# A graph attention layer on one core: a reordered front, and group 1 in the general step

## What was changed

Tile 2 of x is loaded by itself, by both load queues, ahead of tile 3. v of tile 0 of group 0 is computed in the front, ahead of M, with the turning of wq spread between its units. The halves of group 1 are turned before M is split, and those of group 2 inside the first softmax. GpSimd makes the differences of x's blocks first and the low parts of x after them. Group 1 uses the general step, with v by seven products; the special third step is gone on all engines, and of the second only small parts are left.

```diff
-        FANCY = 2
+        FANCY = 1
-        FIRST_UNITS = ((1, 0), (1, 1), (2, 0), (2, 1), (3, 0), (3, 1), (1, 2), (2, 2), (3, 2), (1, 3), (2, 3), (3, 3))
-        TURN_WQ_AFTER = (3, 2)
+        FIRST_UNITS = ((1, 0), (1, 1), (2, 0), (2, 1), (3, 0), (3, 1), (1, 2), (2, 2), (3, 2), (0, 0), (0, 1),
+                       (0, 2), (1, 3), (2, 3), (3, 3), (0, 3))
+        TURN_WQ_AFTER = {(0, 0): (0, 1), (0, 1): (2, 3)}
 ...
         def load_front(queue, quadrants):
-            load_tiles(queue, quadrants, 1, 1, x_tile1_loaded)
+            load_tile(queue, quadrants, 1)
             load_w(queue, quadrants, 0)
+            load_tile(queue, quadrants, 2)
 ...
             load_front(sp, (0, 1))
-            load_tiles(sp, range(C), 2, 3, x_tiles23_loaded)
+            load_tile(sp, range(C), 3)
 ...  (tensor)
-            idle_products(16)
+            idle_products(14)
 ...
+            def first_logits():
+                pe.wait_ge(m_kept, H)
+                for c in range(C):
+                    pe.wait_ge(first_z_low, c + 1)
+                    for r in range(R):
+                        rows = slice(r * P, (r + 1) * P)
+                        nc.tensor.matmul(raw_logits[:, r], zT[:, c, HIGH, rows], xT[:, 0, c, :, rows],
+                                         start=(c == 0 and r % H == 0), stop=False, skip_group_check=True)
+                        mm = nc.tensor.matmul(raw_logits[:, r, HIGH], zT[:, c, LOW, rows], xT[:, 0, c, HIGH, rows],
+                                              start=False, stop=(c == C - 1), skip_group_check=True)
+                mm.then_inc(logits_ready, 1)
 ...
             def first_step():
+                pe.wait_ge(v_low, R)
                 for i in range(C):
-                    if i > 0:
-                        pe.wait_ge(v_low, i)
 ...
-                pe.wait_ge(first_z_low, 1)
-                v_tile(0, 0, FIRST_V_BANK)
-                logits_of(0, 0, first=True)
+                first_logits()
 ...  (the end of a step: group 1 too now has what groups 2 and up had)
-                if not second:
-                    v_product(g, slot, 1)
-                    ...
-                    return
-                pe.wait_ge(z_added, 3 * (g - 1) + 1)
-                v_tile(slot, 0)
-                logits_of(g, slot)
-                v_tile(slot, 1)
-                v_tile(slot, 2)
-                v_tile(slot, 3)
+                v_product(g, slot, 1)
+                pe.wait_ge(residual_added, R * g)
+                v_product(g, slot, 5)
+                ...
 ...  (vector)
             turn_tile(1)
             tile_part(1, 0)
             w_part(0)
             w_part(1)
-            turn_tile(2, x_tiles23_loaded)
-            turn_tile(3, x_tiles23_loaded)
+            turn_tile(2)
             tile_part(2, 1)
+            turn_tile(3)
             tile_part(3, 2)
             turn_wk(0)
-            turn_tile(0, x_tile0_loaded)
+            turn_tile(0)
+            tile_part(0, 3)
             add_w()
 ...
             wk_part(3)
-            tile_part(0, 3)
+            turn_half(0, 0, True)
+            turn_half(0, 1, True)
+            v_part(0, FIRST_TILES[3], 3)
             for j in range(C - 1):
                 m_part(j)
 ...
             def first_step():
                 for k in range(H):
                     add_m(k)
-                for k in range(H):
-                    m_sums_part(k)
-                turn_half(0, 0, True)
                 first_z_part(0)
-                turn_half(0, 1, True)
+                m_sums_part(0)
                 for i in range(1, C - 1):
                     first_z_part(i)
                 w_sum_part(2)
                 first_z_part(C - 1)
                 turn_links(0, 0, 0)
+                m_sums_part(1)
                 w_sum_part(3)
-                v_part(0, FIRST_TILES[3], 3)
                 fold_and_mask(0)
                 subtract_max(0)
+                turn_half(1, 0)
                 softmax(0, True)
+                turn_half(1, 1)
                 blocks_part(0)
 ...  (gpsimd)
-                if first:
-                    for i in (0, 1, 2):
-                        add_t(g + 1, i, first)
-                    for i in T_ORDER[0:3]:
-                        t_part(g + 1, i)
-                    add_t(g + 1, 3, first)
-                    t_part(g + 1, 3)
-                    return
+                if first:
+                    pool.wait_ge(turned, halves_before(1) + 2)
                     for i in range(R):
                         add_t(g + 1, i, first)
+                    turn_lows()
                     for i in T_ORDER:
                         t_part(g + 1, i)
 ...
```

More of the change, by code:

```diff
@@ L108, in gnn_layer @@
         adj_loaded = [sem("adj_loaded0"), sem("adj_loaded1")]
-        x_tile1_loaded, x_tiles23_loaded, x_tile0_loaded = sem("x_tile1_loaded"), sem("x_tiles23_loaded"), sem("x_tile0_loaded")
+        x_tile_loaded = [sem(f"x_tile_loaded{r}") for r in range(R)]
         w_loaded = [sem(f"w_loaded{h}") for h in range(2)]
@@ L211, in plain_v_before @@
         def plain_v_before(g):
-            return 2 * R if g == G - 1 else R * g
+            return FANCY * R if g == G - 1 else R * g
         def w_rows_of(c, s):
@@ L244, in gnn_layer, with load_tile @@
                    raw_logits[:, 2:4].rearrange("p r s n -> p (r s n)"), attended[0][:], attended[1][:]]
-        def load_tiles(queue, quadrants, first, last, loaded):
-            blocks_of = slice(first * C, (last + 1) * C)
+        def load_tile(queue, quadrants, r):
+            blocks_of = slice(r * C, (r + 1) * C)
             for q in quadrants:
-                queue.dma_start(x_quads[q * Q:(q + 1) * Q, blocks_of], x_cols[0, q, :, blocks_of]).then_inc(loaded, 16)
+                queue.dma_start(x_quads[q * Q:(q + 1) * Q, blocks_of], x_cols[0, q, :, blocks_of]).then_inc(x_tile_loaded[r], 16)
         def load_w(queue, quadrants, h):
@@ L271, in steps @@
             step(1, 0, 1, second=True)
-            step(2, 1, 0, third=True)
+            step(2, 1, 0)
             step(3, 1, 1)
@@ L320, in _ @@
             load_front(sp, (0, 1))
-            load_tiles(sp, range(C), 2, 3, x_tiles23_loaded)
+            load_tile(sp, range(C), 3)
             load_w(sp, range(C), 1)
             load_quads(wk_quads[:, 0:C], wk_cols[0], wk_loaded[0])
-            load_tiles(sp, range(C), 0, 0, x_tile0_loaded)
+            load_tile(sp, range(C), 0)
             for h in range(2):
@@ L388, in z_product, with v_tile @@
                 mm.then_inc(z_done, 1)
-            def v_tile(slot, r, banks=V_BANK):
-                split_product(two_rows(product[banks[r]][:]), lambda c, s: xT[:, slot, c, s, r * P:(r + 1) * P],
+            def v_tile(slot, r):
+                split_product(two_rows(product[V_BANK[r]][:]), lambda c, s: xT[:, slot, c, s, r * P:(r + 1) * P],
                               w_rows_of).then_inc(v_ready, 1)
@@ L405, in v_product, with logits_of @@
                 mm.then_inc(v_done, 1)
-            def logits_of(g, slot, first=False, tiles=range(R)):
+            def first_logits():
[9 more added lines that the diff above has]
+                mm.then_inc(logits_ready, 1)
+            def logits_of(g, slot, tiles=range(R)):
                 for r in tiles:
[L409 to L413, removed]
+                    if r % H == 0:
                         pe.wait_ge(z_low, 2 * (g - 1) + r // H + 1)
@@ L474, in _ @@
             pe.wait_ge(blocks_cleared, 1)
-            idle_products(16)
+            idle_products(14)
             for r, c in FIRST_UNITS:
                 if c == 0:
-                    pe.wait_ge(tile_low, r)
+                    pe.wait_ge(tile_low, FIRST_TILES.index(r) + 1)
                 if c < H:
@@ L486, in _ @@
                     mm.then_inc(v_ready, 1)
-                if (r, c) == TURN_WQ_AFTER:
+                if (r, c) in TURN_WQ_AFTER:
                     pe.wait_ge(identity_ready, 2)
-                    for j in range(C):
+                    for j in TURN_WQ_AFTER[r, c]:
                         turn_wq(j)
@@ L495, in _ @@
                               lambda c, s: wqT[:, c, s, :]).then_inc(m_ready, 1)
-            pe.wait_ge(tile_low, R)
             def first_left(c, i, s):
@@ L512, in first_step, with step @@
                     mm.then_inc(first_z_ready, 1)
-                pe.wait_ge(first_z_low, 1)
-                v_tile(0, 0, FIRST_V_BANK)
-                logits_of(0, 0, first=True)
-            def step(g, half, slot, first=False, second=False, third=False, last=False):
+                first_logits()
+            def step(g, half, slot, first=False, second=False, last=False):
                 if first:
@@ L521, in step @@
                 pe.wait_ge(turned_low, halves_before(g) + 2)
-                plain = second or third
-                if plain:
-                    pe.wait_ge(v_low, R if second else R * g - R + 2)
                 z_product(g, slot, 1)
-                if not plain:
```

(151 more changed lines are left out.)

## What the kernel has to compute

```python
output = x @ weight; q = x @ wq; k = x @ wk              # x: 128 x 64 x 512, float32
alpha  = einsum('bno,bmo->bnm', q, k)
alpha  = softmax(maximum(alpha, 0) * (adj != 0), axis=1)
y      = layernorm(x + einsum('bnm,bmo->bno', alpha, output))
```

## Where the time went without the edit

| | before |
|---|---|
| time, median of 3 runs | 462.17 us (462.02 to 462.31) |
| the profiled execution | 462.2 us, span 460.2 us |
| TensorE (PE) busy | 449.6 us, 98% |
| VectorE (DVE) busy | 336.9 us, 73% |
| ScalarE (ACT) busy | 263.1 us, 57% |
| GpSimd (POOL) busy | 327.2 us, 71% |
| chain that ended last | PE 92%, POOL 3%, SP queue 2%, DMA 1% |

### One profiled run, no edit

One profiled execution on the slowest core, in us unless ns is written; L12 is line 12 of the kernel. 1 busy time (PEld: TensorE's weight loads), 2 busy tenths in 40 slices (PEclk: granted clock), 3 DMA queues, 4 the chain that ended last, 5 costly groups with the idle time before them and its releaser, 6 DMA issues.

```text
span 460.2 us, 9293 instructions
## 1 busy us (share of the span) xinstructions
PE 449.6 (98%) x3343; PEld 429.3 (93%) x3343; DVE 336.9 (73%) x618; ACT 263.1 (57%) x443; POOL 327.2 (71%) x292
## 2 busy tenths in 40 slices
PE   7999999999999999999999999999999999999994
PEld 5788998999999999999999999999999999999983
DVE  4889798767768677676877677677667767765676
ACT  4645444766573746657374756648375664837352
POOL 1203979788879697787959778796977878797213
PEclk9999999999999999999999999999999999999998
DMA  8943341586270736427082633608173450502204
GB/s 203 249 119 78 107 90 27 144 220 209 49 230 10 189 100 147 139 61 218 6 213 72 177 108 76 205 5 240 44 182 103 89 195 1 180 4 93 91 1 183
DMA packets 72806, 55.88 MB, mean 121 GB/s; under 512 B 20560, under 2 KB 55376, under 8 KB 72784
## 3 DMA queue, kind: packets, MB, share of 16 engines
q1 hardware_dynamic: 72336, 55.20, 43.6%
q10 hardware_dynamic: 448, 0.39, 0.3%
HBM read 38.80 MB, written 16.78 MB: 121 GB/s over the span
## 4 chain that ended last, share of the span: by engine, by line
PE 92%; POOL 3%; SPq 2%; DMA 1%; DVE 0%; ACT 0%; issue 0%; POOLq 0%; DVEq 0%
PE product L366 60%; PE attended L366 9%; PE attended L456 9%; PE raw_logits L419 9%; PE raw_logits L421 3%; DMA x_sb<-in_L_gnn_wq 1%; PE raw_logits L366 1%; POOL xT L1259 1%; SPq L249 1%; POOL t_raw L1306 1%; SPq L253 1%; SPq L286 0%; PE attended L439 0%; POOL t_split L1310 0%; PE attended L464 0%
## 5 line engine op out<-in xcount | busy, mean ns | idle before, releaser
L1259 POOL TENSOR_TENSOR xT<-halfT,xT 128x1024 fp32r<-128x1024 f32 x30 | 72.1, 2430 | 62.1 <-ACT xT L602 62.1
L366 PE MATMUL product<-w_split,xT 128*128 128x256 f32 (+1 forms) x624 | 98.1, 307 | 1.2 <-DVE xT L865 1.2
L1310 POOL TENSOR_TENSOR t_split<-t_raw,t_split 128x512 fp32r<-128x512 f32 x60 | 77.2, 1299 | 29.1 <-ACT t_split L660 29.1
L366 PEld LDWEIGHTS product<-w_split,xT 128*128 128x128 f32 x624 | 86.1, 190 | 6.9 <-DVE xT L865 1.6
L366 PE MATMUL product<-t_split,m_split 128*128 128x256 f32 x720 | 91.2, 283 | 0.5 <-POOL t_split L1310 0.5
L366 PEld LDWEIGHTS product<-t_split,m_split 128*128 128x128 f32 x720 | 89.4, 192 | 1.9 <-issue 0.6
L366 PE MATMUL product<-xT,m_split 128*128 128x256 f32 (+1 forms) x588 | 80.7, 292 | 0.0
L366 PEld LDWEIGHTS product<-xT,m_split 128*128 128x128 f32 x588 | 76.9, 191 | 3.2
L981 DVE TENSOR_TENSOR x_sb<-attended,x_sb 128x512 f32<-128x512 f32 x60 | 39.7, 683 | 34.2 <-PE attended L456 34.0
L419 PE MATMUL raw_logits<-xT,zT 128*128 128x256 f32 x256 | 61.0, 329 | 0.0
L421 PE MATMUL raw_logits<-xT,zT 128*128 128x128 f32 x256 | 57.0, 223 | 0.0
(11 more groups left out here) (106 smaller groups left out, 722.7 us busy)
## 6 DMA issues: line engine op xcount, KB each, us to landing
x_sb<-in_x SPq DMA_DIRECT2D x16, 1024.0 KB, 5.0
x_quads<-in_x SPq DMA_DIRECT2D x60, 256.0 KB, 4.5
out<-x_sb SPq DMA_DIRECT2D x15, 1024.0 KB, 4.5
adj_sb<-in_adj SPq DMA_DIRECT2D x128, 16.0 KB, 1.8
t_raw<-in_L_gnn_wk SPq DMA_DIRECT2D x16, 64.0 KB, 3.7
x_sb<-in_L_gnn_wq SPq DMA_DIRECT2D x2, 512.0 KB, 5.7
out<-x_sb SPq DMA_DIRECT2D x4, 256.0 KB, 2.0
x_sb<-in_L_gnn_weight SPq DMA_DIRECT2D x6, 128.0 KB, 4.0
```

The source lines that it names most:

```text
L366: mm = nc.tensor.matmul(bank, stationary(c, s), moving(c, t), start=(starts and c == 0 and s == t), stop=(c == last and s == LOW), skip_gr ...
L1259: nc.gpsimd.tensor_tensor(xT[:, slot, h * H:(h + 1) * H, LOW, :], halfT[:, h], xT[:, slot, h * H:(h + 1) * H, HIGH, :].bitcast(F32), ALU.s ...
L1310: nc.gpsimd.tensor_tensor(t_split[:, i, :, LOW, :], t_raw[:, i], t_split[:, i, :, HIGH, :].bitcast(F32), ALU.subtract).then_inc(t_low, 1)
```

## A guess before measuring

The prediction took TensorE, 98% busy, to set the pace; 0.7 (front) + 0.5 (GpSimd wait) + 0.9 (group 1's v) - 0.3 (second turns) gave about 1.8 us gained, hence 460.4 us, range 458.6 to 461.8 us.

## Timing with the edit

Run time stayed within half a per cent, up by 0.47%.

The changed kernel takes 464.44 us (median of 6 runs, 464.29 to 465.10), the kernel before 462.18 us in the same rounds: ratio 1.0047 (95% interval 1.0037 to 1.0057). It is 2.3 us (0.5%) slower, where 1.8 us of gain was forecast.

A forecast was written before the change was run, and what follows sets the result against it.

The forecast's parts named there:

- TensorE sets the pace: Whole span: TensorE is 98% busy, so time moves by what leaves its queue, less the new waits.
- GpSimd's 0.47 us: Start of step 1: TensorE's 0.47 us wait for GpSimd's split of x's differences goes, as group 1's halves turn earlier.
- Tile 0's products moved ahead of M: Front: twelve v products (2.88 us) move ahead of M and partly fill 1.83 us of two waits; 0.7 us gained.
- The new wait for tile 3: Front: tile 3, now coming by itself behind tile 2, should make TensorE wait about 0.7 us.
- Seven products in place of 48: Group 1's v: 48 products of 512 columns, about 11.0 us, become seven at 1.44 us, 10.1 us; 0.9 us gained.
- The first pair of turns: VectorE, ahead of M's split: two turns of 1.24 us each, with no separate delay priced.
- The second pair: VectorE, inside the first softmax: two turns of 1.24 us each delay the first attended product by some 0.2 to 0.4 us.
- The strongest other side: Both pairs of turns (2.5 us each) land whole on TensorE's path: about 465 us, or 463.4 us; slower given 0.09.

## Review

### Why the prediction was wrong

**The main cause.** The change made GpSimd start its work for group 1 at 31 us in place of 41 us, beside VectorE's sums of M's blocks and splits of w's sums. VectorE's operations with two inputs in SBUF then waited for GpSimd's: four sums of 0.42 us took 0.57 to 2.63 us and two splits of 1.28 us together 2.72 us, 6.3 us too long in all up to z's first split. The trace shows no wait of VectorE from 28 to 62 us in which this could be made up, so M's last split, z's splits and the first softmax came late, and TensorE waited 0.6, 1.1 and 0.7 us for them. With one operand of each of these four sums read from PSUM, and no change in any engine's order, they took 0.41 to 0.42 us and the time fell by 1.47 us, from 463.11 us (with the edit of the second cause) to 461.64 us. This agrees with the Trainium skill, page "SBUF — State Buffer", section "Who interferes with whom": a VectorE instruction with two SBUF inputs contends with a GpSimd instruction that reads SBUF, the later one being blocked, and one with at most one SBUF input, outside the two-port modes, does not.

**The second cause.** In group 1's v TensorE stood 1.58 us. ScalarE's list puts its copy of product 7 (the fourth of the seven in time) behind the first normalisations, and in this one step the shift that those need came late from GpSimd, at 74.2 us, 2.1 us after that product had ended; in the step after it came 1.4 us before the end. With that copy alone moved ahead, the kernel took 463.11 us, 1.33 us less. Together the two edits bring 464.44 us to 461.64 us, which is 0.5 us (0.13%) under the kernel before.

Point by point:

- *TensorE sets the pace; the time moves by what leaves its queue, less the new waits.* True as a frame: the starts of TensorE's stages account for the whole difference of the two traces (2.9 us from group 2's z on). But the new waits were priced by what the change adds to VectorE's list, and not by how long instructions that were already there take beside another engine. This is the step that failed: it put at nothing what grew to 6.3 us on VectorE; with the sums' 4.9 us of that taken out, 1.47 us of the time came back.
- *GpSimd's 0.47 us goes, since the halves are turned earlier.* It went, and this was counted as pure gain. The same early start is what blocked VectorE: a cost of which the forecast held nothing.
- *Tile 0's products moved ahead of M gain 0.7 us.* M started 2.29 us later in the profiled execution, against the 2.72 us that leave the place behind z: a gain of 0.43 us, or 0.88 us counted from the first product's start. The new wait for tile 3 is 0.34 us, with 0.7 forecast. The size was about right, but the gain did not reach the first attended product. The first product itself started at 7.67 to 8.28 us in the seven traces with the new loads, and at 7.65 us in the one of the kernel before: a cost of up to 0.6 us of which the forecast held nothing, and whose cause is not shown.
- *Seven products in place of 48 gain 0.9 us.* From v's start to the next z it was 14.67 us before and 15.59 us after; less the wait of 1.58 us that is 14.01, a gain of 0.66 us. The step was taken to run without waits as the later groups' does, where v to the next z takes 13.76 us; this second wait is the other term that the forecast put at nothing. In the trace GpSimd enters this step later relative to TensorE (its split began 1.1 us behind the first attended product, and 2.5 us ahead of it in the step after), and the chain that ended last runs from that split through GpSimd's list to the late shift.
- *The first pair of turns, ahead of M's split, costs nothing* (no price was given). Right: with GpSimd held back the turns stayed where they were, and z's 48 products ran without a wait, 11.04 us as in the kernel before.
- *The second pair costs 0.2 to 0.4 us at the first attended product.* The wait there was 0.75 us with VectorE late, and 0.40 us once the sums were no longer blocked, which fits. That the turns alone make those 0.40 us is not shown: in the same trace long splits on VectorE also stand ahead of the softmax.
- *The strongest other side, both pairs of turns whole on the path, 463.4 to 465 us.* The time lay in this range, for another reason: with the turns left where the change put them, the copy moved ahead and the operands read from PSUM brought 461.64 us. The 465 us is the two pairs of 2.5 us less 2.1 us of gain; how the 463.4 us comes about was not worked out.

With both causes taken out some 0.5 us of gain was left of the 1.8 us forecast. The front as a whole was then level with the kernel before (first attended product at 56.76 us against 56.83), VectorE's splits of w's sums still taking 2.71 us in place of 1.28 beside GpSimd, and group 1's v brought about 0.4 us (14.27 us against 14.67). That the long splits are what the front still lacks is not shown.

### What to carry to other kernels

Before work is moved earlier on GpSimd, look at what VectorE does in that stretch: count its operations with two inputs in SBUF, and price each as if it had to wait for the GpSimd operation under way. Where an operand still stands in PSUM, reading it from there takes such an operation out of the conflict, in the same time here (0.41 us against 0.42); the bank must then be kept until it is read, so here the first logits wait for the sums. When a special step is replaced by the general one, check for each engine that it enters the step as early, relative to the others, as the general order expects.

### What was not expected of the hardware

Beside GpSimd's splits of 128x1024, a VectorE operation of 0.42 us with both inputs in SBUF took up to 2.63 us, with one in PSUM 0.41 us. GpSimd loses as well: with the splits of M's sums beside them, its differences took 2.15 and 2.27 us in place of 1.30. Holding GpSimd back until VectorE's sums were made kept VectorE's early rows short, but its later ones became long (2.43 and 1.78 us), VectorE stood idle for 3.82 us behind ScalarE's list, and the time did not fall (464.86 us). A hold moves the conflict and stops whatever stands behind it in other engines' lists.
